# Constant products placed where TensorE waits in a ViT tower with two mixture-of-experts layers

**Trace summary.** One profiled execution on the slowest core, in us unless ns is written; L12 is line 12 of the kernel. 1 busy time (PEld: TensorE's weight loads), 2 busy tenths in 40 slices (PEclk: granted clock), 3 DMA queues, 4 the chain that ended last, 5 costly groups with the idle time before them and its releaser, 6 DMA issues.

```text
span 544.9 us, 10542 instructions
## 1 busy us (share of the span) xinstructions
PE 465.7 (85%) x3776; PEld 442.5 (81%) x3776; DVE 342.3 (63%) x1011; ACT 274.7 (50%) x624; POOL 268.8 (49%) x335
## 2 busy tenths in 40 slices
PE   2858877979797979688898889779999999999993
PEld 2847866979696969587897779779999989899992
DVE  4776347444746574558765788489965687564541
ACT  4324545374557544674467477566347444444331
POOL 0425543243536323476585579975664247334341
PEclk9969878588889898889799899999999999999998
DMA  8800010500020005000302227001300030003000
GB/s 343 346 1 1 1 40 0 145 2 0 1 92 0 1 2 192 0 2 1 90 2 82 81 93 223 0 2 55 102 18 1 1 104 10 7 2 102 18 2 17
DMA packets 21637, 29.75 MB, mean 55 GB/s; under 512 B 7264, under 2 KB 17320, under 8 KB 21072
## 3 DMA queue, kind: packets, MB, share of 16 engines
q1 hardware_dynamic: 21584, 29.07, 16.1%
HBM read 28.07 MB, written 0.99 MB: 53 GB/s over the span
## 4 chain that ended last, share of the span: by engine, by line
PE 53%; DVE 21%; ACT 12%; issue 8%; POOL 3%; DMA 1%; DVEq 0%; POOLq 0%; ACTq 0%
PE banks L222 20%; ACT xn L287 4%; PE banks L657 4%; PE banks L633 2%; DVE z_raw L1701 2%; PE banks L1914 2%; PE banks L1910 2%; PE banks L1912 2%; PE banks L1915 2%; PE banks L1911 2%; PE banks L1814 2%; DVE score_max_recip L543 2%; PE banks L2052 1%; PE banks L2053 1%; PE banks L2054 1%
## 5 line engine op out<-in xcount | busy, mean ns | idle before, releaser
L1086 POOL TENSOR_TENSOR z<-z_raw,zh 128x296 fp32r<-128x296 f32 x136 | 111.7, 822 | 184.5 <-ACT zh L1280 184.2
L1280 ACT ACTIVATE zh<-z_raw 128x296 fp32r<-128x296 f32 x136 | 60.6, 445 | 68.1 <-DVE z_raw L1701 67.1
L1688 DVE TENSOR_TENSOR z_raw<-gates,banks 128x296 f32<-128x296 f32 (+1 forms) x88 | 40.3, 458 | 43.0 <-PE banks L222 34.6
L1275 ACT ACTIVATE banks<-banks 128x296 f32<-128x296 f32 x72 | 29.0, 403 | 50.6 <-PE banks L222 50.5
L222 PE MATMUL banks<-xh,gate_up_high 128*128 128x296 f32 x144 | 46.5, 323 | 3.1 <-DVE z_raw L1701 1.6
L222 PE MATMUL banks<-xh,big 128*128 128x296 f32 x128 | 36.5, 370 | 13.6 <-DVE z_raw L1701 13.5
L1272 ACT ACTIVATE banks<-banks,pack 128x296 f32<-128x296 f32 x64 | 30.6, 478 | 27.2 <-PE banks L222 27.1
L222 PE MATMUL banks<-xr,gate_up_low 128*128 128x296 f32 x144 | 43.1, 300 | 0.0
L222 PE MATMUL banks<-xl,gate_up_high 128*128 128x296 f32 x144 | 43.1, 300 | 0.0
L222 PE MATMUL banks<-xr,gate_up_high 128*128 128x296 f32 x144 | 43.1, 299 | 0.0
L222 PE MATMUL banks<-xh,gate_up_low 128*128 128x296 f32 x144 | 43.0, 298 | 0.0
(11 more groups left out here) (268 smaller groups left out, 1544.9 us busy)
## 6 DMA issues: line engine op xcount, KB each, us to landing
gates<-gate_rows_of_chunks SPq DMA_DIRECT2D x68, 148.0 KB, 3.7
gate_up_low_raw<-in_w_ffn SPq DMA_DIRECT2D x9, 512.0 KB, 4.7
big_raw<-in_w_ffn SPq DMA_DIRECT2D x3, 1024.0 KB, 14.6
big_raw<-in_patches SPq DMA_DIRECT2D x3, 888.0 KB, 10.8
down_low_raw<-in_w_ffn SPq DMA_DIRECT2D x9, 128.0 KB, 4.5
mid_raw<-in_w_att SPq DMA_DIRECT2D x1, 1152.0 KB, 7.5
mid_raw<-in_patches SPq DMA_DIRECT2D x1, 888.0 KB, 4.8
out<-h SPq DMA_DIRECT2D x4, 222.0 KB
```

The costliest lines, as they stand in the source:

```text
L1086: pool.tensor_tensor(zl[:, s % RING1], zg[:, s % RING1], zh[:, s % RING1].bitcast(F32), ALU.subtract).then_inc(low_done, 1)
L1275: act.activation(gate_bank(s), gate_bank(s), ACT.Silu).then_inc(activated, 1)
L1280: act.activation(zh[:, s % RING1], zg[:, s % RING1], ACT.Copy).then_inc(high_done, 1)
L1688: dve.tensor_tensor(z[q:q + n], gates[e][q:q + n], banks[q:q + n, UP, 0:NT], ALU.mult).then_inc(times_up_done, 2 * n // 128)
```

**Timings so far.**

| | before |
|---|---|
| median of 3 runs (lowest to highest) | 550.48 us (545.26 to 550.69) |
| the profiled execution, its time and its span | 546.7 us, 544.9 us |
| mean granted TensorE clock | 0.923 |
| busy: PE, PE weight load | 85%, 81% |
| busy: VectorE, ScalarE, GpSimd | 63%, 50%, 49% |
| chain that ended last | PE 53%, DVE 21%, ACT 12%, issue 8% |

**Reference program.**

```python
h = tok(x, W_proj, b_proj, cls_token, pos_embedding)
h = h + L0_attn(layernorm(h))      # latent = x @ basis.T; 12 heads, softmax; ctx of values
h = h + L0_ffn(layernorm(h))       # router, top 2 of 8; gelu(x @ down) @ up; layer norm of the sum
h = h + L1_attn(layernorm(h))      # w = x @ w_qkv; token softmax per head; @ w_out
h = h + L1_ffn(layernorm(h))       # router, top 2 of 8, silu(gate) * up @ down, shared expert
```

**Patch.**

`keep_busy(n)` issues n products of the identity with 112 columns of a constant, in f32, into columns 400 to 512 of a PSUM bank (1 or 3), which nobody reads. It has no wait of its own. It stands ahead of the turned rest of the first normalisation (30), at three points of chunk 1's attention (6, 4 and 12, the last after a wait for the projection of chunk 3, which `down` of tile 0 waits for before as well), ahead of seven hidden tiles in stages 0 to 2 (39 in all), and ahead of the turned gates of chunk 3 (8): 99 products.

```diff
+    BUSY_FIRST = {(0, 8): 8, (0, 14): 8, (1, 6): 3, (1, 8): 8, (1, 13): 3, (1, 14): 5, (2, 14): 4}
...
                 if t == G["gturn"]:
+                    if c == NC - 1:
+                        keep_busy(8)
                     gates_pe(pe, M0, c, MISC0)
...
+            def keep_busy(n, bank=1, start=False):
+
+                for _ in range(n):
+                    pe.matmul(banks[:, bank, 400:512], const[:, C_ID:C_ID + 128], const[:, C_SB:C_SB + 112], start=start, stop=start)
+
             def window(w):
...
+                    if (w, t) in BUSY_FIRST:
+                        keep_busy(BUSY_FIRST[w, t])
                     if s >= 2:
                         hidden(w, t)
...
             turn_pe(pe, n_early(0), xn1, T_BANK)
+            keep_busy(30, 3, True)
             rest_turned(n_early(0), xn1, T_BANK)
...
             values_pe(pe, 1, 0)
+            keep_busy(6, 3, True)
             for j in range(NJ):
                 u_pe(pe, 1, j)
+            keep_busy(4, 3, True)
             values_pe(pe, 1, 1)
...
             hidden(0, 1)
+            pe.wait_ge(h0_done.sem, h0_done.at(NC - 1, 2))
+            keep_busy(12, 1, True)
             gates_pe(pe, M0, 0, MISC0)
```

**After the run.** Run time went down by 1.5%.

The changed kernel takes 539.3 us in the median of 4 runs (538.0 to 541.92), where the kernel before took 548.03 us beside it (545.26 to 550.69). The ratio is 0.9849, with a 95% interval from 0.9811 to 0.9886: 1.5% faster, some 8.3 us. The changed kernel's profile is of its slowest run, 541.92 us, and that of the kernel before is of a run of 546.7 us, so the two traces show a smaller step than the medians: span 540.1 us against 544.9. A ratio compares the runs of a kernel that lie within 1.5% of its fastest; runs above that are left out of it.

A forecast was written before the change was run, and what follows sets the result against it. TensorE was taken to set the pace, often at half clock after pauses. Of 25 us of useful missing clock, 16 us would return, less 2 us for products: 14 us gained, 536 us, between 524 and 546.

The forecast's parts named there:

- 14 us of gain: Whole kernel: 16 us of returned clock less 2 us for the added products, giving 536 us.
- TensorE sets the pace at half its clock, after pauses: Where the change acts: TensorE granted 0.50 from 80 to 85 and 100 to 110 us, each such stretch following a pause.
- the three pauses that were named, 3.0, 1.93 and 7.1 us: Waits before low stretches: 3.0 us for the first gates, 1.93 ahead of a stage 0 tile, 7.1 for first turned input.
- The two at 80 and at 150 us: Low stretches of TensorE without pause at 80 to 85 us (clock 0.50) and at 150 to 155 us (0.61).
- Two thirds of 25 us of clock come back, 16 us: From 27 to 272 us: 37 us missing, some 30 treated, about 5 on pauses, 25 left; about two thirds return.
- as was feared for the short context and turning products there: Around 100 us: these products are short and may let the clock fall even with the pause before them filled.
- The products cost 16 to 19 us, all but 2 in pauses: All 99 products, 0.16 to 0.19 us each: nearly all lie in pauses, perhaps 2 us cost where waits have shrunk.
- The 30 products in the wait of 7.1 us, as part of the gain: Wait for the first turned input: 30 products take some 5 us of 7.1; the low stretch at 30 to 37 is treated.

**Why the prediction was right in its side and range, and where its sum was off.**

The forecast was 536 us, between 524 and 546, faster by over 1% with a chance of 0.76; it counted on 14 us of gain. Measured were 539.3 us, ratio 0.9849, a gain of 8 to 9 us. The main cause is the clock of TensorE. The same 99 products at the same places with 8 columns instead of 112 gave 549.75 us beside 550.08 (ratio 1.0011), while with 112 columns TensorE's missing clock (its busy time times one minus the granted clock) between the first turned input, at 25 us, and that of stage 3, at 280 to 287 us, fell from 32.4 to 17.9 us.

- **TensorE sets the pace at half its clock, after pauses.** Right where it was looked at closely. Ahead of a tile of stage 0 a pause of 1.93 us was followed by products at half clock; with 8 products in it the tile ran at full clock at the same distance, 2.41 us against 2.40. But the three pauses that were named, 3.0, 1.93 and 7.1 us, belong to the low stretches from 95, 123 and 27 us. The two at 80 and at 150 us, which were named with them, follow other and shorter pauses: 1.49 and 0.35 us ahead of 75, where the clock falls, and 1.83 us ahead of 146, where it falls a microsecond later. The Trainium skill, TensorE: Matmul & The Clock Gate, section "What's actually happening", says that a monitor sets the clock gate at one of two levels by how busy TensorE has lately been. By that rule filled pauses keep the clock, and the trace agrees where 112 columns fill them: 1.00 from 80 to 85 us, where it was 0.50. But the busy time that the profile prints is not what the gate follows: with 8 columns it showed 5.00 of 5 us busy at a clock of 0.50.

```profile
74.17 0.40 PE L608 MATMUL banks<-mid,mh 128*128 128x296 f32 x1 [1.49 <-DVE mid L525]
...
145.86 0.54 PE L222 MATMUL banks<-xh,big 128*128 128x296 f32 x2 [1.83 <-DVE z_raw L1701]
```

- **Two thirds of 25 us of clock come back, 16 us.** Nearly right: 14.5 us came back in the profile. That profile is the slowest of four runs, at a mean clock of 0.952; the others had 0.958 to 0.963, which by an estimate (538 us times 0.006 to 0.011) is 3 to 6 us more. So the clock came back about as forecast or better, and the gain in time is small for another reason. From 100 to 110 us the clock did fall, to 0.50, in spite of the filled pause of 3.0 us, as was feared for the short context and turning products there; that these are the reason is argued, as pauses of 0.32 and 0.61 us also stand ahead of the fall. The granted clock came back there only after 110 us.
- **The products cost 16 to 19 us, all but 2 in pauses.** This is the term that was mis-sized. The cost was scaled by columns from f32 products of 222 columns, 157 ns a record. Measured were 115 ns a record, 0.23 us a product, 22.8 us for 99. At full clock a group of 16 records took 1.98 us with 112 columns and 1.90 us with 8, so columns hardly count at this size. The Trainium skill, TensorE: Matmul & The Clock Gate, section "Back-to-back issue gap", says that the spacing of a stream of weight loads and products is set by both. The trace agrees in that 8 columns with as many weight loads took nearly as long as 112; its 115 ns for 112 columns of f32 is more than the 81 ns for 128 that the Trainium skill states there, and the measured figure is the one that counts here. Pauses and added products together grew by 4.8 us, not 2, and the rest of TensorE's time by 3.1. With 8 columns, where the clock came back by only 2.8 us, pauses and products grew by 1.6 us. So about 2 us are the products' own, and about 3 us are likely gain that turned into waits for other engines; this split is argued from two profiles, not shown by a run.
- **The 30 products in the wait of 7.1 us, as part of the gain.** This failed. They kept the clock at 1.00 to 34 us, where TensorE has nothing to do, and left two pauses of 1.10 and 0.98 us with thin work between; the clock then stood at half from 34 to 42 us, under the projection of chunk 2, and again from 58 to 66 us. From the first turned input to the second the changed kernel needs 32.8 us, the one before 31.3; but kernels with the same work up to there as one of these two needed 31.2 to 32.6 us, so this shows that nothing was won, and not that 1.5 us were lost. With the 30 left out the kernel took 539.44 us at a ratio of 0.9834, not told apart from the changed kernel's 0.9849. With 5 more products ahead of the first latents and 5 behind, the clock stayed at 1.00 to 57 us and the distance was 30.3 us.
- **Where the gain sits.** The stages' 47 products alone gave a ratio of 0.9900, the 6, 4 and 12 of the first part alone 0.9914. Their product, 0.9815, is near the 0.9834 of both together: within intervals of 0.7 to 0.8% the two halves add up, 5.5 and 4.7 us. In clock they gave unlike amounts: in one profile each, the 47 brought back 13 us of missing clock, all of it after 113 us, and the 6, 4 and 12 brought back 6 us, all of it before. So clock that comes back is worth a different time in each place.

What stays open: whether the 30 products help or harm by less than half a per cent, what brings the low stretches from 57 to 66 us, and why the clock falls in stage 0 of the changed kernel and not where only the stages have products. There the two kernels have nearly the same pauses before the same work; the first two lines are of the changed kernel, where the clock is 0.50 from about 147 to 151 us, the last two of the other, where it stays at 1.00:

```profile
145.45 0.61 PE L643 MATMUL banks<-const,sx 74*111 74x74 f32 x4 [0.85 <-ACT sx L553]
146.81 0.42 PE L405 MATMUL banks<-const,gx 74*9 74x74 f32 x4 [0.74 <-DVE gx L391]
...
146.73 0.61 PE L643 MATMUL banks<-const,sx 74*111 74x74 f32 x4 [0.85 <-ACT sx L553]
148.09 0.42 PE L405 MATMUL banks<-const,gx 74*9 74x74 f32 x4 [0.75 <-DVE gx L391]
```

So the pauses near a place do not settle alone whether the clock falls there, and part of what a group of products wins may hang on when in the run it stands.

**What to carry to other kernels.**

Read the granted clock beside the busy share: a stretch that is fully busy at 0.50 has a price, and the pause ahead of it is the first thing to try to fill. As far as these runs go, fill only pauses that are followed by dense work, fill all of them up to that work, use wide products (8 columns gave nothing), and price a filler by a measured record of its own size. Value a stretch of full clock only where TensorE has work: the rest is spent on fillers, or comes back as waits for other engines. Then run the groups of fillers apart, as one of them may do nothing.

**What the runs showed of the hardware that was not expected.**

- Low stretches come in steps: counted as length times one minus clock, each missed 1.7 us or a multiple of it (1.7, 3.4, 5.1, 6.8, 8.5 us in these profiles). So a pause that is filled almost far enough may give nothing, and a shift of a few microseconds can add or remove a step; in stage 0 of the changed kernel there is one step that the kernel with products in the stages only does not have.
- That may be why a kernel with pauses spreads: the kernel before ran from 545.53 to 551.89 us in 12 of 13 runs of one comparison, at mean clocks from 0.932 down to 0.909.
- A product that counts as busy need not keep the clock: 60 records of 8 columns, one behind the other from 25.75 us on, saw it fall at 29 us, where 60 of 112 columns at the same place kept 1.00 to their end.
- An f32 product appears as two records, and at full clock they stand about 114 ns apart with 112 columns (1.98 us for 16, less the last one's 0.27 us, over 15 steps) and about 110 ns with 8 (1.90 us, less 0.26).
